# A Macaron block in one kernel: heads in pairs, feature products at 64 rows, chunk 0 and chunk 3 in halves

## The edit

- Two heads form a pair. An episode of the TensorE stream is: the second feature product of the next pair, the mix of the pair before, the scores of this pair, the first feature product of the pair after the next one's first head, then other chunks' work. One copy moves a pair's scores to SBUF (16 copies for 32), and the division is by pairs (16 for 8). `feat` has four buffers for three.
- The feature product takes the 64 rows that hold data, for q and k each, in place of 128 rows with zeros.
- x is loaded, and chunk 0 passes layer 0, in two halves of two tiles; so does chunk 3 in layer 1.
- The scaling of the normalization (`norm_apply`) moves from VectorE to GpSimd, but for chunk 0 and, in layer 1, chunk 3. Mean and variance come from `bn_aggr`, one for each tile. `spread_v` is four `tensor_scalar` for one `tensor_tensor`.
- Layer 0 of chunk 2 is up to its up-products ahead of the loop. Layer 1 of chunk 2 comes after the loop, in whole.
- W1 is loaded from ScalarE's queue; ten matmuls on the identity stand ahead of TensorE's first work.

The diff, cut (removed lines are left out where the kernel above shows them; `fill_1` and `fill_3` are of the same kind as the two shown):

```diff
-TILES = (4, 4, 4, 4)
-NC = len(TILES)
-FIRST = tuple(sum(TILES[:c]) for c in range(NC))
-NT = max(TILES)
-ALL = sum(TILES)
+NC = 4
+NT = 4
+ALL = NC * NT
 CHUNK = NT * P
+PAIRS = HEADS // 2
+NPAIRS = NC * PAIRS
+WARMUP = 10
+EARLY = ((0, 0, 2), (0, 2, 2), (1, 0, 4), (2, 0, 4), (3, 0, 4))
+LATE = ((0, 0, 4), (1, 0, 4), (2, 0, 4), (3, 0, 2), (3, 2, 2))
+UNITS = (EARLY, EARLY, LATE)
+ON_DVE = ((0, 1), (0, 1), (3, 4))
...
-        proj_padded = sb("proj_padded", [P, 2, HEADS, F], F32R)
+        proj_packed = sb("proj_packed", [P, HEADS, F], F32R)
...
+        S = SO[:, 0:2 * P]
+        O = SO[:, 2 * P:2 * P + 2 * NB * VW]
...
+            load_x(1)
             sp.dma_start(wqkv_rows[:, :, :], w_qkv.rearrange("(s r) d -> r s d", s=3)).then_inc(w_loaded[W_QKV], 16)
             sp.dma_start(w2[:, :, :], W2.rearrange("(i p) d -> p i d", p=P)).then_inc(w_loaded[W_W2], 16)
+            load_x(2)
             sp.dma_start(b2_bc[:, :], b2.rearrange("(a d) -> a d", a=1).broadcast_to([P, D])).then_inc(w_loaded[W_B2], 16)
             sp.dma_start(wout_rows[:, :], w_out).then_inc(w_loaded[W_OUT], 16)
+            load_x(3)
+            load_x(4)
             sp.wait_ge(rows_set, 1)
             load_proj(0)
             load_proj(1)
+            sp.dma_start(bout_bc[:, :], b_out.rearrange("(a d) -> a d", a=1).broadcast_to([P, D])).then_inc(w_loaded[W_BOUT], 16)
             sp.wait_ge(pool_set, 3)
             move_ones(0)
+            move_ones(1)
             move_qk(0)
...
+            def turn_normed(k, u, bank):
+                unit = UNITS[k][u]
+                c, t0, n = unit
+                for t in range(n):
+                    wait_normed(pe, k, u, t + 1)
+                    mm = pe.transpose(bank[:, t * P:(t + 1) * P], xn[k][:, c % 2, t0 + t, :], ident[:, :])
                 mm.then_inc(turned[k], 1)
...
-                    mm = pe.matmul(wide[n % 2][:, s, tokens(c)], proj_padded[:, s, h, :],
-                                   qk_packed[:, c % 2, h, tokens(c)], start=True, stop=True)
+                    krows = slice(s * KROWS, (s + 1) * KROWS)
+                    mm = pe.matmul(wide[n % 2][:, s, :], proj_packed[krows, h, :], qk_packed[krows, c % 2, h, :],
+                                   start=True, stop=True)
...
+            def mix_pair(m):
+                c, p = divmod(m, PAIRS)
+                wait(pe, scores_out, m + 1)
+                wait(pe, attn_ready, m)
+                if p == 0:
+                    wait(pe, v_spread, NB * (c + 1))
+                mix(2 * m)
+                mix(2 * m + 1).then_inc(mixed, 1)
+            def episode(m):
+                wait(pe, feat_ready, 2 * m + 2)
+                if m + 1 < NPAIRS:
+                    feature_product(2 * m + 3)
+                if m:
+                    mix_pair(m - 1)
+                score(2 * m)
+                score(2 * m + 1).then_inc(scored, 1)
+                if m + 2 < NPAIRS:
+                    wait(pe, feat_ready, 2 * m + 3)
+                    feature_product(2 * m + 4)
...
+            def fill_0(p):
+                if p == 0:
+                    turn_normed(1, 2, GB)
+                    wait(pe, hidden_ready[0], NI * 4)
+                    wait(pe, xn_hi[1], 3)
+                    qk_product(0, GC)
+                    qk_product(1, GB)
+                if p == 1:
+                    for i in range(NI):
+                        ffn_down(0, 3, i, GA)
+                if p == 2:
+                    wait(pe, qk_lo_ready, 3)
+                    v_product(GC)
+                    wait(pe, qk_lo_ready, 4)
+                    turn_normed(0, 4, GB)
+                if p == 3:
+                    wait(pe, x1_ready, 4)
+                    wait(pe, v_ready, 2)
+                    up(0, 4, (0, GA), (1, GC))
+                    up_high(0, 4, 2, GB)
+                    lows(0, 4, (2, GB))
+                    wait(pe, hidden_ready[0], NI * 4 + 1)
+                    up(0, 4, (3, GA))
...
+            def fill_2(p):
+                if p == 0:
+                    wait(pe, x1_ready, 5)
+                    turn_normed(1, 4, GA)
+                    wait(pe, x2_ready, 1)
+                    turn_normed(2, 0, GC)
+                    wait(pe, v_ready, 3)
+                    wait(pe, xn_hi[1], 5)
+                    qk_product(0, GB)
+                    qk_product(1, GA)
+                if p == 1:
+                    wait(pe, qk_lo_ready, 7)
+                    turn_attn(1, GB)
+                    wait(pe, qk_lo_ready, 8)
+                    up(1, 0, (0, GA))
+                    up(1, 0, (1, GC))
+                    wait(pe, hidden_ready[1], 1)
+                    up(1, 0, (2, GA))
+                    wait(pe, hidden_ready[1], 2)
+                    up(1, 0, (3, GC))
+                if p == 2:
+                    wait(pe, attnT_ready, 2)
+                    out_product(1, GB)
+                    wait(pe, hidden_ready[1], 3)
+                    v_product(GA)
+                    wait(pe, hidden_ready[1], 4)
+                    ffn_down(1, 0, 0, GC)
+                    ffn_down(1, 0, 1, GC)
+                if p == 3:
+                    ffn_down(1, 0, 2, GC)
+                    ffn_down(1, 0, 3, GC)
...
+            for _ in range(WARMUP):
+                pe.matmul(GC[:, 0:P], ident[:, :], ident[:, :], start=True, stop=True)
...
+            turn_normed(0, 1, GB)
+            pe.wait_ge(w1_lo_ready, 1)
+            up(0, 0, (0, W0A), (1, W0B), (2, GC))
+            pe.wait_ge(b1_ready, 1)
+            up(0, 0, (3, SO))
+            up(0, 1, (0, W1B), (1, GA))
+            pe.wait_ge(hidden_ready[0], 1)
+            up(0, 1, (2, W0A))
+            pe.wait_ge(hidden_ready[0], 2)
+            up(0, 1, (3, W0B))
             pe.wait_ge(w_loaded[W_QKV], 16)
             for s in range(3):
                 pe.transpose(W1A[:, s * D:(s + 1) * D], wqkv_rows[:, s, :], ident[:, :])
             pe.wait_ge(w_loaded[W_OUT], 16)
             pe.transpose(W1A[:, 3 * D:4 * D], wout_rows[:, :], ident[:, :]).then_inc(w_turned, 1)
+            turn_normed(0, 2, GB)
             pe.wait_ge(w_loaded[W_W2], 16)
+            pe.wait_ge(hidden_ready[0], 3)
             for i in range(NI):
+                ffn_down(0, 0, i, GC)
+            pe.wait_ge(hidden_ready[0], 4)
+            for i in range(NI):
+                ffn_down(0, 1, i, SO)
+            up(0, 2, (0, W1B), (1, GA))
+            pe.wait_ge(hidden_ready[0], 7)
+            up(0, 2, (2, W0A))
+            pe.wait_ge(hidden_ready[0], 8)
+            up(0, 2, (3, W0B))
+            pe.wait_ge(x1_ready, 1)
             turn_normed(1, 0, GB)
+            turn_normed(1, 1, GC)
+            pe.wait_ge(x1_ready, 2)
+            ffn_down(0, 2, 0, SO)
+            ffn_down(0, 2, 1, SO)
...
+            ffn_down(0, 2, 2, SO)
+            ffn_down(0, 2, 3, SO)
+            turn_normed(0, 3, GB)
+            pe.wait_ge(proj_ready, 1)
+            pe.wait_ge(ones_moved, 32)
             feature_product(0)
             pe.wait_ge(qk_lo_ready, 2)
             feature_product(1)
             pe.wait_ge(v_ready, 1)
+            up(0, 3, (0, GC), (1, GA))
+            wait(pe, feat_ready, 1)
+            feature_product(2)
+            up(0, 3, (2, GB))
+            pe.wait_ge(hidden_ready[0], NI * 3 + 1)
+            up(0, 3, (3, GC))
+            pe.wait_ge(hidden_ready[0], NI * 3 + 3)
+            pe.wait_ge(x1_ready, 3)
...
+            mix_pair(NPAIRS - 1)
+            up(1, 2, (0, GA), (1, W0A), (2, W0B))
+            pe.wait_ge(x3_ready, 2)
+            up(1, 2, (3, GC))
+            turn_attn(3, W1A)
+            pe.wait_ge(hidden_ready[1], 2 * NI + 1)
             for i in range(NI):
+                ffn_down(1, 2, i, GA)
+            out_product(3, W1B)
+            out_product(4, SO)
+            pe.wait_ge(hidden_ready[1], 3 * NI)
+            turn_normed(2, 3, GB)
+            turn_normed(2, 4, GC)
+            up(1, 3, (0, W0A), (1, W0B), (2, W1A))
+            pe.wait_ge(x2_ready, 4)
+            up(1, 3, (3, W1B))
+            pe.wait_ge(x2_ready, 5)
+            up(1, 4, (0, SO), (1, GB))
+            pe.wait_ge(hidden_ready[1], 3 * NI + 1)
+            up(1, 4, (2, W0A))
+            pe.wait_ge(hidden_ready[1], 3 * NI + 2)
+            up(1, 4, (3, W0B))
+            pe.wait_ge(hidden_ready[1], 3 * NI + 3)
             for i in range(NI):
+                ffn_down(1, 3, i, W1A)
+            for i in range(NI):
+                ffn_down(1, 4, i, GC)
...
+            def scores_copy(m):
+                wait(act, scored, m + 1)
+                nc.scalar.copy(scores_sb[:, :, :, :].rearrange("p h t q -> p (h t q)"), S).then_inc(scores_out, 1)
...
+            def step(m):
+                if m + 1 < NPAIRS:
+                    exp(2 * m + 3)
+                scores_copy(m)
+                if m + 2 < NPAIRS:
+                    exp(2 * m + 4)
...
+                for t in range(n):
```

(152 more changed lines are left out.)

812 lines of the change are left out of this document (380 added, 432 removed).

## The program it belongs to

```python
def ffn(h):
    return relu(h @ W1 + b1) @ W2 + b2

def attn(x):                                  # q, k, v: blocks of 32 tokens, per head
    q, k, v = split(x @ w_qkv.T)
    qp = elu(einsum('bhcsd,hdf->bhcsf', q, proj)) + 1.0
    kp = elu(einsum('bhcsd,hdf->bhcsf', k, proj)) + 1.0
    kv = einsum('bhcsf,bhcsd->bhcfd', kp, v)
    num = einsum('bhcsf,bhcfd->bhcsd', qp, kv)
    z = 1.0 / (einsum('bhcsf,bhcf->bhcs', qp, kp.sum(axis=3)) + 1e-08)
    return heads_joined(num * z[..., None]) @ w_out.T + b_out

x = x + 0.5 * ffn(layernorm(x))
x = x + attn(layernorm(x))
x = x + 0.5 * ffn(layernorm(x))
```

## Baseline

| | |
|---|---|
| time, median of 2 runs | 170.83 us (168.74 to 172.92) |
| the profiled execution: its time | 168.35 us |
| the profiled execution: its span | 166.6 us |
| TensorE matmul busy | 127.8 us, 77% of the span |
| VectorE busy | 110.9 us, 67% |
| ScalarE busy | 82.9 us, 50% |
| GpSimd busy | 48.1 us, 29% |
| chain that ended last, by engine | PE 51%, DVE 17%, issue 17%, ACT 8% |

### Profiler output for the unedited kernel

How to read it: one execution, slowest core, us unless ns; L and a number is a source line. 1 busy time by engine, 2 the same in 40 slices (tenths; PEclk the granted TensorE clock), 3 DMA queues, 4 the chain that set the end, 5 groups by cost and what they waited for, 6 DMA issues and landing times.

```text
span 166.6 us, 4332 instructions
## 1 busy us (share of the span) xinstructions
PE 127.8 (77%) x1845; PEld 100.6 (60%) x1845; DVE 110.9 (67%) x261; ACT 82.9 (50%) x130; POOL 48.1 (29%) x38
## 2 busy tenths in 40 slices
PE   0389389818999937999989999469996589813991
PEld 0269367615768814768967985347983467712791
DVE  3667688995875599799976849982448932156001
ACT  3125374227787353689378368555657325101330
POOL 2436139844008622036405005900000500023000
PEclk9999999987999996999999999996999858995589
DMA  5867002960046000009000023600010000020001
GB/s 160 233 102 198 2 0 91 317 99 0 4 157 226 4 0 0 4 12 363 13 0 4 0 65 128 249 7 4 0 56 11 4 4 0 2 63 0 0 0 63
DMA packets 10618, 11.02 MB, mean 66 GB/s; under 512 B 740, under 2 KB 6888, under 8 KB 10600
## 3 DMA queue, kind: packets, MB, share of 16 engines
q1 hardware_dynamic: 10592, 10.75, 21.5%
q10 hardware_dynamic: 8, 0.00, 0.0%
HBM read 2.36 MB, written 1.05 MB: 20 GB/s over the span
## 4 chain that ended last, share of the span: by engine, by line
PE 51%; DVE 17%; issue 17%; ACT 8%; POOL 2%; DMA 2%; POOLq 1%; DVEq 0%
PE G L280 10%; PE wide L303 8%; DVE xn L657 4%; PE SO L314 4%; ACT expo L547 3%; DVE feat L675 3%; PE G L272 3%; PE G L288 3%; PE G L264 3%; PE SO L329 3%; DVE stats L638 3%; PE G L273 3%; PE G L274 3%; PE wide L272 2%; PE wide L280 2%
## 5 line engine op out<-in xcount | busy, mean ns | idle before, releaser
L675 DVE SCALAR_TENSOR_TENSOR feat<-expo,wide 128x1024 f32<-128x1024 f32 x32 | 38.8, 1217 | 16.1 <-ACT expo L547 16.1
L547 ACT ACTIVATE expo<-wide,minus_one 128x1024 f32<-128x1024 f32 x32 | 35.5, 1114 | 16.0 <-PE wide L303 15.9
L815 POOL TENSOR_TENSOR rstd<-var_eps,minus_half 128x4 f32<-128x4 f32 x12 | 13.2, 1104 | 88.1 <-DVE var_eps L649 88.1
L280 PE MATMUL G<-w,hidden 128*128 128x128 f32 x224 | 28.0, 278 | 0.0
L280 PEld LDWEIGHTS G<-w,hidden 128*128 128x128 f32 x224 | 27.1, 193 | 1.2
L303 PE MATMUL wide<-qk_packed,proj_padded 128*128 128x512 f32 x64 | 24.1, 463 | 2.3 <-DVE feat L675 2.3
L264 PE MATMUL G<-ident,xn 128*128 128x128 f32 x44 | 9.9, 356 | 13.3 <-DVE xn L657 13.3
L314 PE MATMUL SO<-feat 128*32 128x32 f32 x1024 | 16.0, 203 | 5.1 <-DVE feat L675 4.9
L530 ACT ACTIVATE hidden<-G,b_cols 128x512 f32<-128x512 f32 x24 | 16.5, 688 | 6.4 <-PE G L274 5.9
L838 POOL TENSOR_TENSOR v_blocks<-v_rows,own_block 128x2176 f32<-128x2176 f32 x4 | 15.5, 3885 | 13.1 <-ACT v_rows L541 13.0
L314 PEld LDWEIGHTS SO<-feat 128*32 128x32 f32 x1024 | 14.1, 117 | 6.0 <-issue 4.8
(11 more groups left out here) (86 smaller groups left out, 180.4 us busy)
## 6 DMA issues: line engine op xcount, KB each, us to landing
qk_packed<-qk_hi SPq DMA_DIRECT2D x16, 256.0 KB, 2.5
qk_packed<-qk_lo SPq DMA_DIRECT2D x8, 256.0 KB, 3.1
x_in<-in_L_attn_x_dram SPq DMA_DIRECT2D x4, 256.0 KB, 5.7
qk_packed<-sixteenth SPq DMA_DIRECT2D x2, 512.0 KB, 6.6
out_dram<-x SPq DMA_DIRECT2D x4, 256.0 KB, 2.4
w<-in_L_ffn_W_dram SPq DMA_DIRECT2D x2, 256.0 KB, 3.9
proj_rows<-in_L_attn_proj_dram SPq DMA_DIRECT2D x6, 64.0 KB, 2.5
wqkv_rows<-in_L_attn_w_qkv_dram SPq DMA_DIRECT2D x1, 192.0 KB, 3.5
```

What stands on the lines that cost most here:

```text
L280: mm = pe.matmul(bank[:, t * D:(t + 1) * D], hidden[f][:, i, t * P:(t + 1) * P], w2[:, i, :], start=(i == 0 and t == 0), stop=(i == NI - 1 ...
L547: nc.scalar.activation(expo[:, n % 2, :, tokens(c)], wide[n % 2][:, :, tokens(c)], ACT.Exp, bias=minus_one[:, 0:1]).then_inc(exp_done, 1)
L675: nc.vector.scalar_tensor_tensor(out=feat[:, n % FEAT_BUFS, :, tokens(c)], in0=expo[:, n % 2, :, tokens(c)], scalar=1.0, in1=wide[n % 2][: ...
```

## Forecast, written ahead of the run

TensorE was taken to set the pace in the loop, with chains of short steps ahead and behind. Head 34, loop 83 and tail 28 made 145 us of span, 147 of time, put at 150 for stalls; range 142 to 163.

## Timing with the edit

Change in run time: -8.5%.

| | before | after |
|---|---|---|
| time, median | 171.51 us (168.05 to 173.31, 10 runs) | 155.53 us (154.06 to 157.71, 11 runs) |
| ratio after to before, 95% interval | | 0.9155 (0.9091 to 0.9218) |
| the profiled execution: time, span | 168.35 us, 166.6 us | 157.04 us, 155.1 us |

A forecast was written before the change was run, and what follows sets the result against it.

The forecast's parts named there:

- where the kernel is bound: Loop, first scores to last mix: TensorE sets the pace, busy 90.2 of 104 us; no other engine above 76.4.
- the work that leaves the loop: Loop: chunk 2's up-products leave in both layers, one set ahead and one behind, 6 us less.
- 2 us for down-products of chunk 2 that leave the loop: Loop: last down-products of layer 1, about 3 us, go behind it; entered in the loop's sum as 2.
- 7 us for feature products at 64 rows: Loop: a head's two matmuls run partly side by side, 6 to 8 us less, entered as 7.
- the episodes by pairs recover 6 us of idle time: Loop: earlier products, half the score copies and less VectorE scaling recover about 6 of TensorE's 14 us idle.
- VectorE's relief: Loop: VectorE freed of most scaling, one of three causes expected together to recover about 6 us of TensorE's idle time.
- The rival: GpSimd scaling at 1.09 us a tile makes normalized tiles late; loop stays 104 us, time about 172; no separate chance given.
- head 34: Ahead of the loop: halves of chunk 0 shorten its chain by some 5 us, added up-products cost 3: 34 us.
- loop 83: First scores to last mix: 104 - 7 - 6 - 2 - 6 = 83 us.
- tail 28: Behind the loop: halves overlap the last chain, busy work keeps the clock up; about 28 us in place of 27.
- the 3 us added for stalls: Whole kernel: 147 us of time raised to 150 for new stalls between lumps of work.

## Afterwards

### Why the prediction was right in the time and wrong in several of its steps

The forecast was 150 us with a range of 142 to 163; the kernel took 155.53 us against 171.51, 0.9155 of the time before (0.9091 to 0.9218).

**Right: where the kernel is bound, and the work that leaves the loop.** The forecast took the loop over heads to be TensorE's, and let two of its five sets of up-products leave it. This is the main cause of the gain as the traces show it: the loop went from 103.5 to 91.8 us, while head and tail took the two sets without growing, 36.9 to 37.8 us and 26.2 to 25.5 us. The forecast took 6 us for the sets at full clock; by the traces one takes about 3 us at full clock and the other 4.6 us, most of it at the lower one, so 7 to 8 us of the 11.7 us that the loop lost. The room was TensorE's idle time outside the loop, which fell from 25.8 to 13.2 us, while the loop's grew from 12.9 to 15.6 us. Not all of that room was put to use: the ten matmuls on the identity at the start, which compute nothing that is used, fill 4.6 us of it, and no run leaves them out. TensorE's waits for normalized tiles fell from 13.3 to 5.6 us.

The runs confirm this cause only in part. On a kernel that takes the heads one by one again, the set from the head was put back into the loop: by the traces the loop grew by 3.4 us and the head shrank by only 0.3 us, but by the medians of four runs it cost 1.3 us (153.95 against 152.68 us, intervals of the ratios overlapping). The other set was not put back. With chunk 3 of layer 1 undivided behind the loop the kernel took 157.54 us, not to be told from 155.53; what the halves of chunk 0, the earlier loads, the order of the up-products and the identity matmuls are worth was not measured apart.

**Wrong: 2 us for down-products of chunk 2 that leave the loop.** They already stood behind the last mix before the change, so nothing of them could leave; that step was a misreading.

**Wrong: 7 us for feature products at 64 rows.** The step failed in what it is worth, not in what it does. The two products of a head do run side by side: 0.49 us in place of 0.73. The page "TensorEngine Tiling (Array Packing)" of the Trainium skill says under "Key Properties" that different tiles can execute their matmuls in parallel, and the trace agrees, with these two numbers. But with the products back at 128 rows the kernel took 155.8 us, no more than with 64. The granted clock in the loop was 0.98 with 128 rows and 0.92 with 64, and TensorE was busy 74.3 us there with the longer products and 76.2 us with the shorter ones; over whole executions the two overlap, 0.941 to 0.965 and 0.912 to 0.944. So the part of the loop's gain that the moved sets do not explain came with shorter products at the clock of the kernel before, 0.92, and would have come with long products at a higher clock. With 64 rows alone put into the kernel before, the granted clock of the whole execution was 0.85 in each of four runs, for 0.908 to 0.918 in the seven of the kernel before beside them, and the kernel became slower, 173.79 us (ratio 1.0227, 1.014 to 1.0314). The kernel before can run at 0.86 too: it did in five of 21 later executions of it, in about 173 us. The traces show where the clock falls: behind the longest wait of the loop, 3.6 us up to 84.0 us, the granted clock was 0.50 from 84 to 86 us, the lower level of 1.2 GHz, and the next pair of products took 0.79 us and not 0.49. The page "TensorE: Matmul & The Clock Gate" of the Trainium skill says under "What's actually happening" that the slow clock is the default and activity releases it, and the trace agrees, with these numbers. Why the clock is lower with the 64-row products than with the others stays open.

**Wrong: the episodes by pairs recover 6 us of idle time.** The forecast expected this of products issued earlier, half as many score copies and a VectorE freed of most scaling. Nothing was recovered: the loop's idle time grew by 2.7 us to 15.6, and 11.3 us of these are waits for the pair's features, nine times, ahead of the first product of an episode. With the heads one by one, the result bank and the division by four heads as before, and all else of the change kept, the kernel took 152.68 us (ratio 0.8927, 0.8815 to 0.9038), 3 us less than with pairs. Its loop is as long, 92.6 us; the 3 us lie in the head, where the first scores start at 33.7 us and with pairs at 37.8. Two runs nearly hid this. With both products of an episode behind the scores the kernel with pairs took 165.42 us: inside a schedule by pairs the early product is worth 10 us, but it only repays what pairing takes. And with single heads but the bank and the division still by pairs it took 167.88 us, and TensorE waited 17.9 us for divisions, against 3.4 us with the division by four. That points to the small bank and not to single heads, though the early products went and came back in the same edits.

**Right in direction, not priced apart: VectorE's relief.** With single heads and all scaling on VectorE the kernel took 157.70 us (157.52 to 158.0), 5.0 us more than the 152.68 us of the same kernel with GpSimd's scaling, and the intervals of the ratios do not touch. This is the largest part of the gain that a run separates. TensorE waited 8.4 us for the division in place of 3.4 and 8.2 us for normalized tiles in place of 5.0. With pairs the same edit spread from 157.15 to 165.42 us and settles nothing.

**The rival did not come.** The prediction's rival was GpSimd, feared to take 1.09 us for the scaling of a tile, read from the one row there was, and 44 us for forty tiles. It took 0.45 us, 15.9 us for its 36 tiles, and TensorE waited 0.4 us for them.

The terms of the sum, in us of span: head 34 against 37.8 measured, loop 83 against 91.8, tail 28 against 25.5, together 145 against 155.1. The head missed because the pairs want one more product ahead of the first scores and its last up-products ran at the lower clock, 0.43 us apart; with single heads it was 33.7 us. In the tail the forecast expected busy work to keep the clock up, and the granted clock there rose from 0.80 to 0.87. The loop missed by the 6 us of idle time and the 2 us of down-products. That the time came as near as it did is in part luck: the 3 us added for stalls covered part of the idle time that was not recovered.

### What to carry to other kernels

When two sets of work are taken out of a loop and put ahead of and behind it, ask what TensorE does there: here it idled 26 of 63 us, and neither end grew. Before a schedule is credited, undo it with the buffers that fitted the old one; undone with the new one's bank of two heads the pairs looked worth 12 us, undone with the old bank of four the kernel became 3 us faster. And read the granted clock beside TensorE's busy time: here matmuls made shorter by a third (0.73 to 0.49 us a pair) gained nothing, since the clock was lower with them.

### What was not expected of the hardware

- The granted clock was lower with the feature products at 64 rows than at 128, in two orders of the work. In the order of the kernel before, in one series of runs: 128 rows 0.908 to 0.918 (seven runs), 64 rows 0.850 to 0.851 (four runs). In the order of the kernel after: 128 rows 0.941 to 0.965 (four runs), 64 rows 0.912 to 0.944 (twelve runs), so there the ranges touch. It is no rule that 128 rows keep the clock: in later series the kernel before ran at 0.859 or 0.860 in five of 21 executions.
- VectorE's scaling of four tiles took 1.11 us alone and 4.13 us while GpSimd spread v, in the kernel before. The two rows, from its timeline:

```profile
77.28 3.89 POOL L838 TENSOR_TENSOR v_blocks<-v_rows,own_block 128x2176 f32<-128x2176 f32 x1 [1.49 <-ACT v_rows L541]
...
77.89 4.13 DVE L657 TENSOR_SCALAR xn<-x,mean,rstd 128x128 f32<-128x128 f32 x4
...
131.87 1.11 DVE L657 TENSOR_SCALAR xn<-x,mean,rstd 128x128 f32<-128x128 f32 x4
```

The page "SBUF — State Buffer" of the Trainium skill describes, under "🔬 SBUF: two separate sides", a port pair that a GpSimd instruction, or a VectorE instruction of certain kinds, holds for its whole length while the other waits. The rows agree in kind: GpSimd's instruction started first, and VectorE's four took 3.0 us longer than alone.
